# Reordering a Macaron layer (FFN, Mamba-2 scan, FFN): masks and B copies ahead of state steps, alternating halves in the second FFN, an earlier row split and weight sum in the head, output laid out by partition

### Which function is being tuned?

```python
def bitlinear(x, w):                       # forward value
    xn = layer_norm(x)                     # eps 1e-6
    x_hat = absmax_quant(xn)               # clips only next to the row's maximum
    w_hat = sign(round(w / (mean|w| + eps))) * mean|w|
    return x_hat @ w_hat.T

def ffn(x):                                # 256 -> 1024 -> 256
    return bitlinear(gelu(bitlinear(x, w_fc)), w_proj)

def attn(u):
    z, xBC, dt = split(u @ in_proj_w.T)    # 512, 512 + 128 + 128, 64
    x, B, C = split(silu(causal_conv4(xBC)))
    dt = softplus(dt + dt_bias)
    y = scan(x, dt, -exp(A_log), B, C) + x * D     # state of 128 per channel, 64 heads of 8
    yg = y * silu(z)
    return rms_norm(yg) * norm_weight @ out_proj_w.T

x = x + 0.5 * ffn(layernorm(x))
x = x + attn(layernorm(x))
x = x + 0.5 * ffn(layernorm(x))
```

### What does the change do?

In the scan, VectorE runs `mask(2)` ahead of `hop(3)`, and `prepare(3)` and `mask(3)` ahead of `hop(5)`; ScalarE copies B of tile 3 ahead of x of tile 3; GpSimd's skip product of tile 3 waits for the gate of tile 2. In the second FFN, TensorE alternates the two halves, VectorE takes the statistics of one tile and one remainder ahead of the last residual, and the subtraction of the mean ahead of a remainder; the moments use one operation less in sequence, and two of one column each at the end. In the head, both row splits come ahead of the magnitude of w_fc, the sum for w_proj ahead of the fourth hidden product, and ScalarE takes the first signs of w_proj ahead of two GELUs. In the input projections, the third normalised half is transposed one product sooner. The output is written as [partition, tile, feature], in two transfers, and the host puts the tiles in order.

```diff
@@ sync
-            for t in range(TILES):
-                sp.wait_ge(s_x, TILES + t + 1)
-                sp.dma_start(out_t[:, t, :], x3[:, t, :]).then_inc(s_out, 16)
-            sp.wait_ge(s_out, 16 * TILES)
+            for h in range(2):
+                sp.wait_ge(s_x, TILES + (h + 1) * HT)
+                sp.dma_start(out[:, h * HT * DM:(h + 1) * HT * DM], flat(x3)[:, h * HT * DM:(h + 1) * HT * DM]).then_inc(s_out, 16)
+            sp.wait_ge(s_out, 16 * 2)
@@ gpsimd, skip(n)
                 pool.wait_ge(s_xt, n + 1)
+                if n == TILES - 1:
+                    pool.wait_ge(s_yg, n)
@@ scalar
+            proj_sign(0)
             act.wait_ge(s_fcs, 1)
             gelu(0, 0)
             gelu(0, 1)
-            proj_sign(0)
...
+            b_copy(3)
             project_copy(3)
-            b_copy(3)
@@ vector, stats(u)
-                for e in range(HT):
+                for e in range(1 if u == 5 else 0, HT):
                     nc.vector.bn_stats(xstat[:, p, e, :], rows[:, (u % 2) * HT + e, :]).then_inc(s_st, 1)
...
+            def stats_of_tile_2():
+                dve.wait_ge(s_x2, HT + 1)
+                nc.vector.bn_stats(xstat[:, 1, 0, :], x2[:, HT, :]).then_inc(s_st, 1)
@@ vector, moments(r)
+                sums = (ps_p, ps_q)[p][:, :, SUM]
                 diagonal(r)
+                dve.wait_ge(s_msq, HT * (r + 1))
+                nc.vector.tensor_scalar(g_sq[:, p, :], g_sq[:, p, :], FFN_EPS, None, ALU.add).then_inc(s_ep, 1)
                 dve.wait_ge(s_pj, r + 1)
...
-                nc.vector.tensor_tensor(g_var[:, p, :], g_sq[:, p, :], g_msq[:, p, :], ALU.add).then_inc(s_ep, 1)
-                dve.wait_ge(s_ep, at + 3)
-                nc.vector.tensor_scalar(g_eps[:, p, :], g_var[:, p, :], 0.0, FFN_EPS, ALU.max, ALU.add).then_inc(s_ep, 1)
+                for e in range(HT):
+                    nc.vector.tensor_scalar(g_eps[:, p, e:e + 1], g_msq[:, p, e:e + 1], g_sq[:, p, e:e + 1], FFN_EPS,
+                                            ALU.add, ALU.max).then_inc(s_ep, 1)
@@ vector, head
             normed(1)
+            rest(0)
+            rest(1)
             dve.wait_ge(l_fc, 16)
             magnitude(w_fc_mag[:, 1, :], w_fc_raw[:, 1, :], fc_abs[:, 1:2], s_abs)
-            rest(0)
...
-            rest(1)
             threshold(proj_s, s_tot2, s_red2, s_thr2, 4)
@@ vector, scan
             prepare(2)
+            mask(2)
             hop(3)
-            mask(2)
...
             residual(0)
-            hop(5)
             prepare(3)
             mask(3)
+            hop(5)
...
             residual(2)
+            stats_of_tile_2()
             hidden(2, 0)
+            hidden(2, 1)
             residual(3)
             stats(5)
-            hidden(2, 1)
             normed(5)
...
             moments(2)
+            less_mean(2)
             hidden(3, 2)
-            less_mean(2)
             added(2)
@@ tensor
-            for j in range(PAIRS):
-                hidden(0, j)
+            hidden(0, 0)
+            hidden(0, 1)
+            hidden(0, 2)
             pe.wait_ge(s_abs2, 2)
             nc.tensor.matmul(ps_tot[:, 4:6], ones_sb[:, :], proj_abs[:, :], start=True, stop=True).then_inc(s_tot2, 1)
+            hidden(0, 3)
...
-            for i in (0, 1, 3, 4, 2):
+            for i in (0, 1, 3, 4):
                 product_xbc(i, 0)
             turn_rows(3)
+            product_xbc(2, 0)
...
             project(2, 2)
+            hidden(3, 0)
+            hidden(3, 1)
             project(2, 3)
-            for j in range(PAIRS):
-                hidden(3, j)
-            project_all(3)
+            hidden(3, 2)
+            project(3, 0)
+            hidden(3, 3)
+            project(3, 1)
+            project(3, 2)
+            project(3, 3)
```

More of the change, by code:

```diff
@@ L116, in macaron_kernel @@
         ghi, glo = g_parts[:, :, 0, :], g_parts[:, :, 1, :]
-        g_mean, g_msq, g_var, g_eps, g_rstd, g_out = [sb(n, [P, 2, HT]) for n in
-                                                      ("g_mean", "g_msq", "g_var", "g_eps", "g_rstd", "g_out")]
+        g_mean, g_msq, g_eps, g_rstd, g_out = [sb(n, [P, 2, HT]) for n in ("g_mean", "g_msq", "g_eps", "g_rstd", "g_out")]
         conv, xc = sb("conv", [P, CB, LEN]), sb("xc", [P, CB, LEN])
@@ L182, in macaron_kernel @@
             sem("s_sdt"), sem("s_diag"), sem("s_eT"), sem("s_eTc"), sem("s_hopT"))
+        s_mean = sem("s_mean")
         s_product, s_added = sem("s_product"), sem("s_added")
@@ L257, in _ @@
             sp.dma_start(tail_sb[:, :], tail).then_inc(l_tail, 16)
-            out_t = out.rearrange("(t p) d -> p t d", p=P)
-            for t in range(TILES):
-                sp.wait_ge(s_x, TILES + t + 1)
-                sp.dma_start(out_t[:, t, :], x3[:, t, :]).then_inc(s_out, 16)
-            sp.wait_ge(s_out, 16 * TILES)
+            for h in range(2):
+                sp.wait_ge(s_x, TILES + (h + 1) * HT)
+                sp.dma_start(out[:, h * HT * DM:(h + 1) * HT * DM], flat(x3)[:, h * HT * DM:(h + 1) * HT * DM]).then_inc(s_out, 16)
+            sp.wait_ge(s_out, 16 * 2)
         @block.gpsimd
@@ L587, in _ @@
                     hidden(4 + h)
[L588 to L592, removed]
+                act.wait_ge(s_x, 3 * TILES)
+                act.dma_start(out, flat(x3)).then_inc(c_out, 16)
+                act.wait_ge(c_out, 16)
             act.nop()
@@ L650, in moments @@
                 p, at = r % 2, 4 * r
+                sums = (ps_p, ps_q)[p][:, :, SUM]
                 diagonal(r)
+                dve.wait_ge(s_msq, HT * (r + 1))
+                nc.vector.tensor_scalar(g_sq[:, p, :], g_sq[:, p, :], FFN_EPS, None, ALU.add).then_inc(s_ep, 1)
                 dve.wait_ge(s_pj, r + 1)
-                nc.vector.tensor_scalar(g_mean[:, p, :], (ps_p, ps_q)[r % 2][:, :, SUM], g_unscale, 1.0 / HID, ALU.mult, ALU.mult).then_inc(s_ep, 1)
-                dve.wait_ge(s_ep, at + 1)
+                nc.vector.tensor_scalar(g_mean[:, p, :], sums, g_unscale, 1.0 / HID, ALU.mult, ALU.mult).then_inc(s_mean, 1)
+                dve.wait_ge(s_mean, r + 1)
                 nc.vector.scalar_tensor_tensor(g_msq[:, p, :], g_mean[:, p, :], -1.0, g_mean[:, p, :], ALU.mult, ALU.mult).then_inc(s_ep, 1)
                 dve.wait_ge(s_ep, at + 2)
-                dve.wait_ge(s_msq, HT * (r + 1))
-                nc.vector.tensor_tensor(g_var[:, p, :], g_sq[:, p, :], g_msq[:, p, :], ALU.add).then_inc(s_ep, 1)
-                dve.wait_ge(s_ep, at + 3)
-                nc.vector.tensor_scalar(g_eps[:, p, :], g_var[:, p, :], 0.0, FFN_EPS, ALU.max, ALU.add).then_inc(s_ep, 1)
+                for e in range(HT):
+                    nc.vector.tensor_scalar(g_eps[:, p, e:e + 1], g_msq[:, p, e:e + 1], g_sq[:, p, e:e + 1], FFN_EPS,
+                                            ALU.add, ALU.max).then_inc(s_ep, 1)
             def less_mean(r):
                 dst = x1 if r < 2 else x3
+                dve.wait_ge(s_mean, r + 1)
                 if r == 0:
@@ L667, in less_mean @@
                 if r >= 4:
-                    dve.wait_ge(s_out, 16 * TILES)
+                    dve.wait_ge(s_out, 16 * 2)
                 for e in range(HT):
@@ L1386 @@
         args.append(nc.dram_tensor(f"in_{name}", a.shape, mybir.dt.from_np(a.dtype), kind="ExternalInput").ap())
-    args.append(nc.dram_tensor("out_0", (LEN, DM), mybir.dt.float32, kind="ExternalOutput").ap())
+    args.append(nc.dram_tensor("out_0", (P, TILES * DM), mybir.dt.float32, kind="ExternalOutput").ap())
     macaron_kernel(nc, *args)
@@ L1390 @@
     r = run_bass_kernel_spmd(nc, maps, core_ids=list(range(CORES)))
-    return np.stack([r.results[c]["out_0"] for c in range(CORES)])
+    return np.stack([r.results[c]["out_0"].reshape(P, TILES, DM).transpose(1, 0, 2).reshape(LEN, DM) for c in range(CORES)])
```

### What does the profiler show before the change?

How to read it: one execution, slowest core, us unless ns; L and a number is a source line. 1 busy time by engine, 2 the same in 40 slices (tenths; PEclk the granted TensorE clock), 3 DMA queues, 4 the chain that set the end, 5 groups by cost and what they waited for, 6 DMA issues and landing times.

```text
span 115.2 us, 1732 instructions; the slowest of 8 cores (113.9 to 115.2 us)
## 1 busy us (share of the span) xinstructions
PE 97.3 (84%) x577; PEld 65.0 (56%) x577; DVE 84.0 (73%) x209; ACT 63.5 (55%) x118; POOL 32.3 (28%) x46
## 2 busy tenths in 40 slices
PE   5878894979997979999989996959989999999500
PEld 1233583778874857854544252827648778776300
DVE  0475997778979699999698597698773675179770
ACT  4118599984862668789974752144028942692000
POOL 2050000002032260046798679313402030003020
PEclk9999999999999999999999999999999999999997
DMA  3989997000000000000000000000000000000202
GB/s 98 231 247 304 324 309 263 9 0 3 3 0 6 0 0 0 0 0 0 0 0 0 0 0 0 0 9 0 3 0 0 0 6 0 0 0 3 97 26 74
DMA packets 1452, 5.80 MB, mean 50 GB/s; under 512 B 160, under 2 KB 672, under 8 KB 928
## 3 DMA queue, kind: packets, MB, share of 16 engines
q1 hardware_dynamic: 1440, 5.66, 16.8%
HBM read 5.13 MB, written 0.52 MB: 49 GB/s over the span
## 4 chain that ended last, share of the span: by engine, by line
PE 54%; DVE 15%; issue 9%; ACT 9%; DMA 7%; POOL 1%; SPq 1%; POOLq 0%; DVEq 0%; ACTq 0%
DMA w_fc_raw<-in_w_fc 7%; PE ps_c L1242 7%; PE ps_p L1043 4%; PE ps_p L1203 4%; PE ps_a L1122 3%; PE ps_p L1136 3%; DVE gates L636 3%; PE ps_p L1122 3%; PE ps_q L1122 3%; PE ps_a L1011 3%; PE ps_a L1013 3%; PE ps_c L1037 2%; ACT g L381 2%; ACT gates L391 2%; PE ps_n L1224 2%
## 5 line engine op out<-in xcount | busy, mean ns | idle before, releaser
L636 DVE SCALAR_TENSOR_TENSOR gates<-g,fc_s,gates 128x512 f16<-128x512 f32 x16 | 11.7, 746 | 7.0 <-ACT gates L391 7.0
L1011 PE MATMUL ps_a<-xhi,w_fc_tern 128*128 128x256 f16 x56 | 12.8, 273 | 1.1 <-DVE w_fc_tern L711 0.5
L281 POOL TENSOR_TENSOR g_rstd<-g_eps,neg_half 128x2 f32<-128x2 f32 x4 | 3.2, 800 | 37.5 <-DVE g_eps L660 37.5
L381 ACT ACTIVATE g<-ps_a,fc_s 128x512 f32<-128x512 f32 x14 | 9.4, 676 | 7.1 <-PE ps_a L1013 7.1
L1013 PE MATMUL ps_a<-xlo,w_fc_tern 128*128 128x256 f16 x56 | 12.8, 273 | 0.0
L391 ACT ACTIVATE gates<-g,fc_s 128x512 f16<-128x512 f32 x16 | 11.4, 720 | 0.4
L276 POOL TENSOR_TENSOR xrstd<-xvar,neg_half 128x2 f32<-128x2 f32 x6 | 5.1, 856 | 17.8 <-DVE xvar L615 17.8
L1055 PE MATMUL ps_q<-ones_f 128*128 128x512 f16 x27 | 8.4, 449 | 1.6 <-POOL w_proj_tern L270 1.3
L1242 PE MATMUL ps_c<-tail_sb,ygT 128*128 128x256 f32 x32 | 7.9, 391 | 1.2 <-ACT bT L483 1.2
L1043 PE MATMUL ps_p<-w_proj_tern,gates 128*128 128x257 f16 x64 | 8.4, 274 | 0.0
L1043 PE MATMUL ps_q<-w_proj_tern,gates 128*128 128x257 f16 x64 | 8.4, 274 | 0.0
(11 more groups left out here) (191 smaller groups left out, 230.7 us busy)
## 6 DMA issues: line engine op xcount, KB each, us to landing
w_in_raw<-in_w_in SPq DMA_DIRECT2D x1, 1344.0 KB, 15.4
tail_sb<-in_tail SPq DMA_DIRECT2D x1, 1042.0 KB, 17.9
w_fc_raw<-in_w_fc SPq DMA_DIRECT2D x1, 1024.0 KB, 8.2
w_proj_raw<-in_w_proj SPq DMA_DIRECT2D x1, 1024.0 KB, 12.4
out<-x SPq DMA_DIRECT2D x4, 128.0 KB, 1.8
front_sb<-in_front SPq DMA_DIRECT2D x1, 320.0 KB, 3.7
front_sb<-in_front SPq DMA_DIRECT2D x1, 256.0 KB, 3.7
```

The lines of the kernel that those rows point to most:

```text
L381: nc.scalar.activation(g[:, i % 3, :], hidden_bank(r, j), ACT.Gelu, scale=fc_scale).then_inc(s_gelu, 1)
L636: nc.vector.scalar_tensor_tensor(pair_view(glo, r, j), halves(g[:, i % 3, :]), g_scale, pair_view(ghi, r, j), ALU.mult, ALU.subtract).then ...
L1011: nc.tensor.matmul(bank[:, b * HALF:(b + 1) * HALF], w_fc_tern[:, k, cols], xhi[STAGE[u]][:, k, tok], start=(k == 0), stop=False)
```

### What were the times without the change?

| | |
|---|---|
| time, median of 3 | 116.88 us (116.62 to 117.12) |
| the profiled execution's own time | 117.04 us |
| its span on the slowest core | 115.2 us (cores: 113.9 to 115.2) |
| TensorE matmuls busy | 97.3 us, 84% |
| VectorE busy | 84.0 us, 73% |
| ScalarE busy | 63.5 us, 55% |
| GpSimd busy | 32.3 us, 28% |
| granted TensorE clock, mean | 0.985 to 0.995 of full |
| output transfers | 4 of 128 KB, median 1.8 us from issue to landing |

### Faster or slower?

Change in run time: -0.42%.

The changed kernel takes 116.5 us (median of 20 runs, 115.47 to 116.89) beside 116.93 us of the kernel before, also of 20 runs (116.5 to 117.5). The ratio is 0.9958, with a 95% interval of 0.994 to 0.9977: about 0.5 us faster, where 2.0 us were forecast. The profiled execution took 116.37 us.

What follows compares the result with a forecast made beforehand. TensorE (84% busy) was taken to bound most of the kernel, waiting on short chains where the change acts. 116.9 - 1.4 (scan) - 0.85 (second FFN) = 114.65 us, taken as 114.9 us for overlapping gains; range 113.9 to 116.2 us.

Steps and rivals of the forecast that it cites:

- the scan's gain: Scan: masks, a preparation and the B copy put earlier end TensorE's waits before products of tiles 1 and 2; -1.4 us.
- the second FFN: Second FFN: two hidden products of the second half ahead of the first half's last projection start remainders sooner; -0.85 us.
- the head: Head: w_fc magnitude about 0.6 us later, but packed ScalarE sets the later pace from 15.8 to 21.5 us; counted 0.
- the output: End of the kernel: one output transfer in place of two; within 0.2 us either way.
- 0.9 us at tile 2: Scan: expected gain at tile 2, a mask or preparation ahead of a state step coming about 1.4 us sooner.
- 0.5 us at tile 3: Scan: further gain expected at tile 3, beyond the 0.9 us at tile 2.
- the gate of tile 2: Scan: gate took 1.64 us beside GpSimd's skip product, otherwise 0.69 us; the new wait parts them and protects the gain.
- The operation put ahead of the last residual: Second FFN: this VectorE operation delays the normalisation about 0.5 us, less 0.37 us for statistics taken early.
- The small moment operations: Moments: fewer small operations are offset by the two separate ones; counted 0.

### Why was the prediction right in direction and wrong in size?

The forecast was 114.9 us, 113.9 to 116.2 us, faster. The time is 116.5 us, about 0.5 us below the 116.93 us of before and above the range. Two steps failed: the input projections had no term in the sum and cost 0.92 us, and the scan's gain, forecast at 1.4 us, was 0.67 us. Up to the last sum, 1.66 us of the 2.25 us summed for the scan and the second FFN came, and 0.92 us went in the input projections and 0.08 us in the last moments, which leaves 0.66 us. The stretches below are from the traces before and after, the ratios of single parts from runs on another chip, each against the kernel before on that chip.

**The main cause: one reordering in the change costs 0.9 us, and the prediction gave it no term.** The change transposes the third normalised half before the product of the third x block instead of after it. ScalarE copies the transposed half only after a tap, which is the first step of the convolution on an earlier product, and that tap waits for a count of five finished products, though it reads the fourth. The fifth is now the one behind the transposes, which themselves wait for the normalisation. ScalarE idled 1.22 us at that tap, and the distance between the two dt products grew from 6.71 to 7.62 us on every core. With this order undone, the distance was 6.70 us again and the rest of the change took 0.9877 (0.9805 to 0.9949, four runs) of the time before instead of 0.9958 (0.994 to 0.9977). With this order alone put into the kernel before, the distance was 7.46 us and the kernel became 0.7% slower (ratio 1.007, 1.0037 to 1.0104). The prediction's sum named the head, the scan, the second FFN and the output, and passed over the input projections between them.

**The scan: forecast -1.4 us, measured -0.67 us.** The prediction counted 0.9 us at tile 2 for the mask ahead of a state step, and 0.5 us at tile 3. The local product of tile 2 did start 1.1 us sooner. But with the mask in front, the next state multiplication on VectorE started 0.12 us after GpSimd's skip product of tile 2 instead of 0.07 us before it, and took 1.69 us instead of 0.69 us. The output product of tile 0 stayed where it was, and what was gained came from tile 3. The prediction had read exactly this collision in the gate of tile 2, at 1.64 us, and did not ask whether the new order would make another. When GpSimd's product was held back until the multiplication was done, with the product order undone as well, the multiplication took 0.69 us and the stretch of the scan became 1.0 us shorter than with the order undone alone (14.26 us instead of 15.26); that is 1.67 us below the kernel before, more than the 1.4 us forecast. This kernel took 0.9788 (0.9717 to 0.9859, four runs) of the time before. The size of the whole forecast, then, is there once these two costs are gone, the second by one wait on GpSimd that the change does not have: 0.9788 of 116.93 us is 114.45 us (113.6 to 115.3 us by the interval).

So the order of the two starts decided which operation was long. The multiplication, with two inputs in SBUF, was long when GpSimd had started first (1.69 us beside 0.69 us), and GpSimd's operation was long when VectorE had (1.75 us beside 1.26 us). The multiplications that write `y_scan` read one input from PSUM, and one that began while GpSimd worked stayed at 0.68 us. The Trainium skill, page "SBUF — State Buffer", section "SBUF: two separate sides", describes this: a VectorE operation with two inputs in SBUF and a GpSimd operation that reads SBUF take the shared port pair as an exclusive lock, and whichever starts first keeps it for its whole length. The traces agree with it in these numbers.

**The second FFN: forecast -0.85 us, measured -0.99 us.** Right, by the mechanism that was named: VectorE idled 2.62 us instead of 3.86 us before the first remainder of the last half, and TensorE waited 0.50 us instead of 1.28 us for the last one. The operation put ahead of the last residual, counted as 0.13 us of loss net of the early statistics, delayed the transposes of the last half by 0.13 us against those of the half before (11.09 instead of 10.96 us). Every kernel with the new order of the second FFN took 23.30 or 23.31 us from the fifth transposes to the last Gram sums, every kernel without it 24.29 or 24.30 us; no run parts its pieces from each other. The small moment operations were counted as 0 and cost 0.08 us on the last stretch (3.73 instead of 3.65 us).

**The head: forecast 0, measured between 0.06 and 0.4 us longer.** The prediction expected the magnitude of w_fc 0.6 us later and ScalarE to set the pace all the same. From ScalarE's magnitude of w_proj to the first dt product the kernel before took 21.34 to 21.36 us on every core; the changed one took 21.40 to 21.42 us on six. On the two others, cores 3 and 5, it took 21.74 and 21.67 us. On core 3 the first input was normalised latest, so the second row split and the w_fc magnitude behind it ran latest, and ScalarE waited 0.22 us for a scale from VectorE: there ScalarE did not set the pace. These two cores were also the slowest at the end (114.6 and 114.2 us), though each also had a long stretch from the last sum to the end of the span (4.47 and 4.37 us). No run takes the changes of the head alone.

**The output: forecast within 0.2 us, measured alone at 0.04 to 0.85 us faster.** With only the output changed, the kernel took 0.9962 (0.9927 to 0.9997) of the time before. The distance from the last sum to the end of the span has a short and a long form; in that kernel seven cores took 3.18 to 3.47 us and one 4.64 us, and in the kernel before four took 3.53 to 3.95 us and four 4.28 to 4.51 us. With either output at least one core of the eight took 4.2 to 4.6 us, and the time is that of the slowest core. In the two kernels that had the new output and the product order undone, the stretches up to the last sum alone came to -1.57 and -2.58 us, and the ratios to -1.44 and -2.48 us; by these middle values nothing is left for the output, but the ratios are known only to about 0.8 us either way. What it gives inside the full change is not settled.

### What carries over to other kernels?

Before producers are reordered, list who waits on their semaphore: a consumer that waits for a count waits for whatever is now last in that count, also where it never reads it, and it holds everything behind it in its own queue. When work on VectorE shifts by even 0.2 us, look what GpSimd starts in that moment, since here the order of two starts decided whether the long operation was on the path. Read a change stage by stage over all cores, as gains of one stage can hide an equal loss in another.

### What did the runs show of the hardware?

A VectorE operation of 128x512 float32 with two inputs in SBUF that began behind one of GpSimd's was either not lengthened, or ended 0.53 to 0.56 us after it, on all cores of the six traces: the multiplication ended at 69.35 + 1.69 = 71.04 us and GpSimd's product at 69.23 + 1.26 = 70.49 us; the gate in the kernel with GpSimd's product held back at 69.71 + 1.25 = 70.96 us, and GpSimd's at 69.16 + 1.27 = 70.43 us.

On the second chip cores 0 to 3, one die, ran the input projections at a lower granted clock in the profiled execution of each of the four kernels (0.83 to 0.88 from 50 to 56 us, the others 1.00), though all cores run the same program. Windows of the kernel with the new output alone, first core 0, then core 4 (columns: stretch, length, busy time of PE, PEld, DVE, ACT and POOL, granted clock, DMA share, GB/s):

```profile
48.00:50.00 2.00, 2.00 (x7) 1.02 (x6) 1.93 (x6) 1.63 (x2) 1.06 (x2) 1.00 0.00 0
50.00:52.00 2.00, 2.00 (x7) 0.79 (x6) 1.97 (x3) 1.99 (x6) 1.86 (x3) 0.85 0.00 0
52.00:54.00 2.00, 1.79 (x9) 0.93 (x6) 1.93 (x4) 1.94 (x6) 0.40 (x2) 0.81 0.00 0
54.00:56.00 2.00, 2.00 (x6) 0.82 (x5) 1.11 (x3) 1.92 (x4) 1.89 (x2) 0.82 0.00 0
...
48.00:50.00 2.00, 2.00 (x8) 1.33 (x7) 1.90 (x8) 1.43 (x5) 0.49 (x1) 1.00 0.00 0
50.00:52.00 2.00, 2.00 (x6) 0.89 (x5) 1.93 (x4) 1.99 (x3) 1.71 (x4) 1.00 0.00 0
52.00:54.00 2.00, 1.79 (x9) 0.90 (x8) 1.93 (x4) 2.00 (x7) 0.97 (x1) 1.00 0.00 0
54.00:56.00 2.00, 2.00 (x6) 0.88 (x6) 1.82 (x4) 1.93 (x5) 1.39 (x2) 1.00 0.00 0
```

Core 0 had 0.81 to 0.85 of the full clock from 50 to 56 us, which lies between the levels of 1.2 and 2.4 GHz, and core 4 had all of it; from 48 to 50 us TensorE was busy the whole time on both, at the full 2.4 GHz. Core 0 took 22.74 us from the first dt product to the scaled x of tile 0, core 4 took 21.85 us. Before the change all cores of the first chip took 21.85 us. The kernel before was not traced on the second chip, but cores 0 to 3 had the lower mean clock and the longer median span in all 23 of its executions there, so the ratios should hold this on both sides.
